# Routing in two places: ranks and slots in a second group of small products at the end of a place

### What does this kernel compute?

```python
x = x + gnn(xn, src, dst, edge_weight) + mix(xn)     # 212,500 edges: gather, weight, sum by target
h = layernorm(x)                                     # T = 12500 tokens, E = 8 experts
probs = softmax(h @ gate_w + gate_b)
idx, prb = argmax(probs), max(probs)
pos = cumsum(one_hot(idx))[own column] - 1           # the token's rank within its expert
kept = pos < C                                       # C = ceil(1.25 * T / E)
buf[idx, pos] = h                                    # a list of tokens for each expert
y = relu(buf @ w1[e] + b1[e]) @ w2[e] + b2[e]        # 256 -> 1024 -> 256
x = x + y[idx, pos] * prb * kept
```

### Which lines change?

With c the place of the expert choice, the ranks go from place c + 2 to the end of place c + 1, the building of the tables from c + 2 to c + 1, the table product from c + 3 to c + 2, and the slots from c + 4 to the end of c + 2 (for a batch of more than four tiles, whose table takes one place more: from c + 5 to the end of c + 3). For this every place gets a last step, "end", behind its unit parts, in which a second group of small products is made and read. Everything that is counted from `slots_at` (the places of the units, their weight loads, gathers and scatters) follows.

```diff
-                build_at.append(max([chosen_at[b] + 2 + i // RT] + build_at[-1:]))
-            slots_at.append(build_at[-1] + 2)
-            assert not b or chosen_at[b] + 2 > slots_at[b - 1]
+                build_at.append(max([chosen_at[b] + 1 + i // RT] + build_at[-1:]))
+            slots_at.append(build_at[-1] + 1)
+            assert not b or chosen_at[b] + 1 > slots_at[b - 1]
...
-        def small_steps(p):
-
+        def small_steps(p, at_end):
+            if at_end:
+                found = [("rank", b) for b in range(len(routes)) if chosen_at[b] + 1 == p]
+                return found + [("slots", b) for b in queued if slots_at[b] == p]
             found = [("logit", t) for t, e in enumerate(enters) if e + 8 == p]
-            for b in range(len(routes)):
-                if chosen_at[b] + 1 == p:
-                    found.append(("sums", b))
-                if chosen_at[b] + 2 == p:
-                    found.append(("rank", b))
+            found += [("sums", b) for b in range(len(routes)) if chosen_at[b] + 1 == p]
             tiles = [t for t in range(T) if build_at[t] + 1 == p]
             if tiles:
                 found.append(("table", tiles))
-            for b in range(len(routes)):
-                if slots_at[b] == p and b in queued:
-                    found.append(("slots", b))
             return found
+
+        def groups_to(p):
+            return sum(1 for i in range(FIRST_C, p + 1) for at_end in (False, True)
+                       if (i < p or not at_end) and small_steps(i, at_end))
...
+        for p in range(FIRST_C, last_c + 1):
+            side[p].append(("end", p))
         PLACES = len(side)
...
                 elif kind == "early":
-                    small_products(k)
+                    small_products(k, False)
...
+                elif kind == "end":
+                    small_products(k, True)
...
-                    read_small(k)
+                    read_small(k, False)
+                elif kind == "end":
+                    read_small(k, True)
...
             def table_group(t):
-                return sum(1 for p in range(FIRST_C, build_at[t] + 2) if small_steps(p))
+                return groups_to(build_at[t] + 1)
...
             def logit_group(t):
-                return sum(1 for p in range(FIRST_C, enters[t] + 9) if small_steps(p))
+                return groups_to(enters[t] + 8)
```

More of the change, by code:

```diff
@@ L1036, in tensor_program, with small_products @@
             small_groups = [0]
-            def small_products(p):
-                steps = small_steps(p)
+            def small_products(p, at_end):
+                steps = small_steps(p, at_end)
                 if not steps:
@@ L1549, in vector_program, with read_small @@
             small_groups = [0]
-            def read_small(p):
-                steps = small_steps(p)
+            def read_small(p, at_end):
+                steps = small_steps(p, at_end)
                 if not steps:
```

### What does the profiler show before the change?

How to read it: one execution, slowest core, us unless ns; L and a number is a source line. 1 busy time by engine, 2 the same in 40 slices (tenths; PEclk the granted TensorE clock), 3 DMA queues, 4 the chain that set the end, 5 groups by cost and what they waited for, 6 DMA issues and landing times. The chain is left out here.

```text
span 2546.3 us, 42888 instructions
## 1 busy us (share of the span) xinstructions
PE 2070.0 (81%) x12911; PEld 1597.8 (63%) x12911; DVE 1508.5 (59%) x5297; ACT 1015.2 (40%) x2450; POOL 1811.6 (71%) x1891
## 2 busy tenths in 40 slices
PE   0069999974677779999999999688889798987898
PEld 0035656543556657777777777566777677776787
DVE  6765555553477777876566666466566466556223
ACT  4743333321344445444344344333444343443233
POOL 7377777777777777777777777777777777734553
PEclk9999999986788888999999999898999899898999
DMA  9856666644566676877677676666787788877996
GB/s 333 274 162 171 174 173 175 171 142 140 175 193 202 194 247 206 262 227 238 224 233 261 229 231 226 215 209 231 273 297 273 275 290 287 287 257 257 338 351 235
DMA packets 279340, 594.44 MB, mean 233 GB/s; under 512 B 48469, under 2 KB 177118, under 8 KB 256863
## 3 DMA queue, kind: packets, MB, share of 16 engines
q0 software_dynamic: 93312, 256.68, 32.9%
q1 hardware_dynamic: 155409, 283.79, 32.3%
q10 hardware_dynamic: 30390, 51.21, 5.5%
HBM read 506.48 MB, written 87.86 MB: 233 GB/s over the span
## 5 line engine op out<-in xcount | busy, mean ns | idle before, releaser
L846 POOL DMA_INDIRECT rows_sb<-xn_scratch,src_sb x1600 | 1534.7, 959 | 522.2 <-issue 516.4
L1102 PE MATMUL bank<-acc 128*128 128x128 f32 (+1 forms) x2624 | 433.3, 321 | 7.0 <-issue 6.9
L934 PE MATMUL bank<-rows_sb,s_sb 128*24 128x256 f32 x3200 | 241.0, 423 | 243.0 <-DMA rows_sb<-xn_scratch,src_sb 234.9
L1125 PE MATMUL bank<-acc 128*128 128x256 f32 x1680 | 421.3, 395 | 0.0
L1102 PEld LDWEIGHTS bank<-acc 128*128 128x128 f32 x2624 | 385.5, 205 | 31.0 <-issue 7.7
L1858 ACT ACTIVATE acc<-bank,acc 128x128 f32<-128x128 f32 (+1 forms) x656 | 212.0, 399 | 419.0 <-PE bank L1102 418.8
L1125 PEld LDWEIGHTS bank<-acc 128*128 128x128 f32 x1680 | 317.3, 197 | 50.4 <-issue 1.3
L1381 DVE TENSOR_TENSOR acc<-acc,bank 128x48 f32 x832 | 170.7, 205 | 268.1 <-PE bank L944 161.8
L934 PEld LDWEIGHTS bank<-rows_sb,s_sb 128*24 128x24 f32 x3200 | 89.8, 108 | 320.7 <-issue 277.0
L1783 ACT COPY sums<-bank 120x256 f32<-120x256 f32 x208 | 76.6, 368 | 371.2 <-PE bank L934 371.2
L1814 ACT ACT_TABLE_LOAD x95 | 121.9, 1283 | 183.0 <-PE bank L1023 182.1
(11 more groups left out here) (239 smaller groups left out, 3509.5 us busy)
## 6 DMA issues: line engine op xcount, KB each, us to landing
acc<-ffn_first_in SPq DMA_DIRECT2D x82, 1028.0 KB, 6.1
acc<-ffn_w_in SPq DMA_DIRECT2D x82, 1024.0 KB
rows_sb<-xn_scratch,src_sb POOLq DMA_INDIRECT x1600
arena<-xn_scratch SPq DMA_DIRECT2D x194, 128.0 KB, 3.1
h_scratch<-arena ACTq DMA_DIRECT2D x97, 256.0 KB
xnt_scratch<-arena SPq DMA_DIRECT2D x97, 128.0 KB, 2.2
arena<-xnt_scratch SPq DMA_DIRECT2D x97, 128.0 KB
arena<-x_in SPq DMA_DIRECT2D x97, 128.0 KB
```

The source lines that it names most:

```text
L846: pool.indirect_dma_start(out=rows_sb[:, c % ROW_SLOTS, :], out_offset=None, in_=xn_d, in_offset=bass.IndirectOffsetOnAxis(ap=src_sb[:, c: ...
L934: m = pe.matmul(psum[0][i * COLS:i * COLS + WIN, 0:D], s_sb[:, p % S_SLOTS, i * GROUP + j, :], early_row(c) if p < EARLY_PAIRS else rows_s ...
L1102: m = pe.matmul(bank[:, i * tokens:(i + 1) * tokens], w1_sb[k % 2][:, h, f * P:(f + 1) * P], xt[:, k % 2, h, 0:tokens], start=h == 0, stop ...
L1125: m = pe.matmul(bank[:, i * D:(i + 1) * D], hid[:, f, i * P:(i + 1) * P], w2_sb[k % 2][:, f, :], start=False, stop=f == FC - 1 and i == 0)
```

### How fast was the old version?

| | before |
|---|---|
| median of 3 runs | 2554.01 us (2548.94 to 2556.23) |
| profiled execution, own time | 2548.02 us |
| its span | 2546.3 us |
| TensorE matmul (PE) busy | 2070.0 us, 81% |
| GpSimd (POOL) busy | 1811.6 us, 71% |
| VectorE (DVE) busy | 1508.5 us, 59% |
| ScalarE (ACT) busy | 1015.2 us, 40% |
| DMA | 594.44 MB, mean 233 GB/s |

### What was predicted before the run?

It took GpSimd's row gathers to bound the kernel until about 2,257 us, then the last tiles' routing and a row of units; 2,554 less 7.75, less 5, plus 4, gave about 2,545 us, range 2,531 to 2,558 us.

### Did it help?

The kernel now needs 0.54% more time.

| | before | after |
|---|---|---|
| median | 2552.36 us (10 runs) | 2564.71 us (10 runs, 2560.2 to 2573.93) |
| ratio, 95% interval | | 1.0054 [1.0039, 1.0068] |
| profiled execution, own time | 2548.02 us | 2564.04 us |
| its span | 2546.3 us | 2562.3 us |

By the medians the kernel became slower by 12.35 us; the ratios in this document lie closer to those of the means (here 2565.52 us and 2551.84 us) than to those of the medians. Busy times hardly moved: TensorE's matmuls took 2070.0 us before, 2063.6 us after. The loss is waiting.

The account below looks back on a forecast made before the run.

Parts of the forecast that it names:

- TensorE has slack there, and the second group with its extra handshakes should vanish in it: Gathering stage, until about 2,257 us: TensorE, busy 173.46 of 200 us, absorbs the second group's handshakes; no cost counted.
- Until about 2,257 us the kernel runs at the pace of GpSimd: Gathering stage: GpSimd's row gathers set the pace, busy for 151.84 us between 1,900 and 2,100 us with only issue gaps.
- About one unit moves ahead of the last gather: Late gathering stage: units start two places earlier, so about one moves into TensorE's slack; an estimated gain of 7.75 us.
- 5 us from units that stand between the last sums and ranks: Last batch: units ready two places sooner fill waits of 5.04 and 4.86 us; 5 of 9.9 us counted as gain.
- the prediction's two terms: The two gains: 7.75 us from a unit ahead of the last gather, 5 us from units between last sums and ranks.
- The strongest way to the other side: Gathering stage: GpSimd held up 1 us for slots in some fifteen batches, ending 15 us later; 2,562 us. Slower: chance 0.15.
- took back 4 us for crowded transfers: Tail behind the last gather: weights, gathers and scatters crowd into a shorter stretch; 4 us added to the time.

### Why the time rose where a fall was predicted

The main cause: the second group of small products makes TensorE wait for VectorE. The second group lets the ranks and the slots come earlier, but TensorE may not write the next group before VectorE has read the last, and VectorE reads this one at the end of its place, behind its work on unit results and the building of the tables. With every unit put back to its old place and only the second groups and the earlier routing kept, the kernel took 2563.56 us against 2550.81 us before, the whole loss; with no second group, and the tables one place earlier, it took 2542.54 us against 2552.35 us. With the units held the loss stands behind the last gather, where no other wait hides this one; how it arises when the units move as well, as in the whole change, is in part open.

How long TensorE waits in all does not tell the price; where it waits does. It waited 95.5 us for such reads, where it had waited 6.0 us. But with second groups in all batches but the last two, and the units at their old places, it waited 83.3 us for them, 62.2 us less for gathered rows (172.7 us, not 234.9 us), and the time was 2552.21 us against 2552.35 us. The profiled executions, one of each kernel, show where the loss with held units lies: behind the last row product, with the same matrix work (the last column is the difference of the medians to the kernel before that ran beside it):

| | last row product ends | from there to the end | TensorE matmuls there | median against before |
|---|---|---|---|---|
| before | 2258.0 us | 288.3 us | 1522 | |
| units held, second groups in all batches | 2262.2 us | 301.2 us | 1521 | +12.8 us |
| units held, second groups in the last two batches | 2260.9 us | 296.8 us | 1521 | +6.7 us |
| units held, second groups in all but the last two | 2266.8 us | 288.2 us | 1521 | -0.1 us |
| no second group, tables one place earlier | 2262.5 us | 282.9 us | 1495 | -9.8 us |
| the whole change | 2267.0 us | 295.3 us | 1461 | +12.35 us |

Point by point:

- "TensorE has slack there, and the second group with its extra handshakes should vanish in it" is the step that failed: it is the only price that the prediction gave to the second groups, and it is nothing. For the gathering stage it holds by itself, as the row with 2266.8 us shows. But the handshakes behind the last gather were not in the sum at all, though nothing hides them there: with second groups in the last two batches alone, and the units held, the kernel took 6.7 us more, with second groups in all batches and the units held 12.8 us more. In the kernel with the whole change TensorE waited 17.3 us for such reads behind the last gathered rows, and 4.9 us before.
- It does not hold for the gathering stage once the units are moved as well: with second groups in all batches but the last two, and those batches' units two places earlier, the loss was 13.4 us. So handshakes and moved units together lose there, where the handshakes alone do not. Whether units two places earlier would lose without second groups wasn't run; one place earlier, without second groups, they were part of a change that gained 9.8 us. How the 13.4 us arise stays open.
- "Until about 2,257 us the kernel runs at the pace of GpSimd" held before: the last gathered rows were multiplied behind a wait of 5.12 us for them. After, TensorE came to them without such a wait, 9.8 us later. These 9.8 us are not plainly loss: in two kernels that were not slower than the one before, they came 4.5 us later (no second group) and 8.8 us later (units held, second groups in all but the last two batches).
- "About one unit moves ahead of the last gather", for 7.75 us, and 5 us from units that stand between the last sums and ranks: the unit did move. Behind the last row product TensorE had 1461 matmuls to do, not 1522, and a unit is 51; yet it took 295.3 us for them, not 288.3 us. Units did come to stand between sums and ranks, and of the 9.9 us of waits ahead of the two 1.21 us were left, but a wait of 5.14 us had come in front of the table products. That an earlier start is worth something shows elsewhere. With second groups in the last two batches alone the kernel lost 6.7 us with the units held, and nothing with these batches' units two places earlier (2550.96 us against 2550.81 us); with one place less and no second group the time fell by 9.8 us, near the 12.75 us of the prediction's two terms. One place is not two, so this bears out the size of the gain only roughly.
- The strongest way to the other side gave about the right time (2,562 us), but not for a reason that these runs bear out. GpSimd did come to wait for slots, in three places of the gathering stage, for 4.3 us in all beyond its usual gaps, and not for 15 us. With the units held it never waited for them in that stage, and the loss was whole. With the token gathers one place later, units moved, the waits vanished too and the time rose to 2571.73 us against 2548.93 us; but there TensorE waited 6.76 us for tokens in front of the last rows, so that run doesn't show what GpSimd's waits cost in the changed kernel.
- The prediction took back 4 us for crowded transfers. TensorE waited 12.3 us for units' tokens behind the last gather, where it had waited 1.8 us. The longest of these waits, 8.18 us behind scatters of kept results, looked like a cause; with those scatters two places later it vanished, and the kernel took 2563.88 us, no less than before that edit.
- The clock added to it. After the waits TensorE's granted clock was lower. Behind the wait of 5.32 us eight table products took 3.78 us, at a granted clock of 0.50 (1.2 GHz); the same eight took 1.98 us in the kernel before, at 1.00 (2.4 GHz) with no wait right in front of them. From the last gathered rows to the last slots the mean was 0.80, and 0.90 before. 438 matmuls in 77.64 us, at the 0.164 us each of before (74.62 over 456), would have been 71.7 us: some 6 us, an estimate, as the mix of the two is not quite the same. The Trainium skill, "TensorE: Matmul & The Clock Gate", Part 1, says that the throttled state is the default and that activity releases it; the trace agrees in kind, with 0.50 behind the wait of 5.32 us.

Could TensorE simply not wait for the read, since ranks and tables lie in different columns? It was not tried, as both are in one PSUM bank; nor was a bank of their own for the ranks, or a VectorE program that reads them ahead of building the tables. The Trainium skill, "PSUM — Partial Sum Buffer", in its section "PSUM bank collisions raise a hardware error", says that TensorE writing and VectorE reading one bank in the same partitions at the same time is an error, whichever columns they touch; no run here shows it.

### What carries over to other kernels?

A buffer that two engines hand back and forth can cost more than the product and the read: the writer also waits for all that the reader's program has in front of the read. Look there before a second exchange is put into the same step. The same exchange can be free in a stage where the writer waits for something else anyway, and cost time in the next stage, so price it stage by stage: with the units held, 78.4 us of such waits ahead of the last gathered rows cost nothing that the runs could tell, while 14.3 us of them behind the last gather, where the kernel before had 4.9 us, went with a loss of 6.7 us. When a change both adds waits and moves work, test the two apart. Here the cheap half of the idea, one place won by building a table earlier with no new exchange, was worth 9.8 us, while the whole of it lost 12.35 us.

### What did the runs show of the hardware that was not expected?

GpSimd's pace in issuing row gathers was nearly the same through the whole gathering stage: mostly 0.95 us each and 0.30 us between, before and after; between 1,900 and 2,100 us it was busy for 151.84 us before and 151.81 us after. Behind a wait of 5.32 us the next eight products of TensorE ran at a granted clock of 0.50 and took 3.78 us; the same eight took 1.98 us in the kernel before, at 1.00.
